# Loading and turning the own rows of three blocks inside the first block's loads

### Which function is being tuned?

```python
# x [4096, 128], adj [4096, 4096], evals [4096], t [1], float32
coefs  = exp(-evals * clip(t, 1e-8))[:, None]
x_spec = einsum('nk,nc->kc', adj, x)              # adj transposed, times x
h      = einsum('nk,kc->nc', adj, coefs * x_spec)
out    = layernorm(x + h, axis=-1)                # eps 1e-5, no scale, no shift
```

### What does the change do?

The first loads now come in the order 0, own rows of block 1, 1, own rows of block 2, 2, own rows of block 3, 3; then the rest in the old order. The own rows of blocks 1 to 3 are turned there. The turned tiles of block 1 are split at once; those of blocks 2 and 3 are copied from PSUM to a new buffer `aside` (even tiles by ScalarE, odd ones by VectorE) and split when their block is on. As up to four blocks are now being summed at a time, the sums of blocks 2 and 3 lie in two of the four banks of `turn_ps`, and turning has the two others until block 3 ends. The ring has eight places; `x` is loaded into `aside` and into `y_sb`/`s_sb` (now one buffer), no longer into the ring's last places, and the given turned copies go to `aside`. The second piece of `x` is shorter (tiles 4 to 7), and tiles 8 to 15 come behind it, ahead of load 1. Two chunks, not five, are followed by the two unread matmuls. From block 4 on the turning stands two chunks later in its block.

```diff
-RAW = 10
+RAW = 8
+ASIDE = 2
 SPLIT = 7
 AHEAD = 4
...
-X_SLOTS = 2
...
+EARLY = [1, 2, 3]
+PARKED = [2, 3]
...
+ASIDE_OF = {2: 0, 3: 1, 6: 0, 7: 1, LAST: 0}
+ASIDE_BEFORE = {6: 2, 7: 3, LAST: 6}
+ORDER = [0, own_load(1), 1, own_load(2), 2, own_load(3), 3]
+ORDER += [load for load in range(FIRST_LOAD[1], LOADS) if load not in ORDER]
...
-X_PIECES = [(0, 4), (4, 16), (16, 24), (24, 32)]
-X_AHEAD_OF = [(0, 0), (0, LOAD // 2), (2, 0), (3, 0)]
+X_PIECES = [(0, 4), (4, 8), (8, 16), (16, 24), (24, 32)]
+X_AHEAD_OF = [(0, 0), (0, LOAD // 2), (1, 0), (2, 0), (3, 0)]
...
+BEGIN = [min(c for c in range(CHUNKS) if block_of_chunk(c) == b) for b in range(BLOCKS)]
+END = [max(c for c in range(CHUNKS) if block_of_chunk(c) == b) + 1 for b in range(BLOCKS)]
...
+            kt = FIRST_KT[b] + j
+            if b == 0:
+                add("turn", CHUNKS_OF[0][-1], kt)
+                add("evict", own + j, kt)
+            elif b in EARLY:
+                add("turn", own + 1 + j, kt)
+                add("park" if b in PARKED else "evict", own + j, kt)
+            elif b not in GIVEN:
+                add("turn", own + 2 + j, kt)
+            if b >= 1 and (b in PARKED or b not in EARLY):
+                at_end = CHUNKS - AHEAD + (kt - FIRST_KT[AT_END[0]]) // 2
+                add("evict", at_end if b in AT_END else END[b - 1] + 13 + j, kt)
...
+        aside = sb("aside", [P, ASIDE, LOAD])
...
+            if first >= 24:
+                return ys_sb[:, (first - 24) * C:(end - 24) * C]
+            return aside[:, first // 16, first % 16 * C:(first % 16 + end - first) * C]
...
+        def turn_bank(kt):
+            return turn_ps[:, kt % 2 if block_of_kt(kt) <= max(EARLY) else kt % OT]
...
+        def parked_there(sequencer, kt):
+            n = kt - FIRST_KT[PARKED[0]] + 1
+            sequencer.wait_ge(parked_by_act, (n + 1) // 2)
+            if n >= 2:
+                sequencer.wait_ge(parked_by_dve, n // 2)
+        def y_bank(b):
+            return turn_ps[:, b, :WIDTHS[b]] if b in PARKED else y_ps[:, b % 2, :WIDTHS[b]]
...
+            def load_turned(b):
+                if b in ASIDE_BEFORE:
+                    sp.wait_ge(at_lo_ready, FIRST_KT[ASIDE_BEFORE[b] + 1])
+                width = OWN * WIDTHS[b] // P
+                k = GIVEN.index(b)
+                sp.dma_start(aside[:, ASIDE_OF[b], :width], adj_turned[k][:, :width]).then_inc(turned_loaded[k], 16)
+            for at, number in enumerate(ORDER):
                 if at >= RAW:
-                    gone, left = ARRIVALS[at - RAW]
-                    if gone == "turned":
-                        sp.wait_ge(at_lo_ready, FIRST_KT[left + 1])
-                    else:
-                        sp.wait_ge(a_lo_ready, CHUNKS_THROUGH[left])
-                        b = block_of_load(left)
-                        if left == own_load(b) and b not in GIVEN:
-                            sp.wait_ge(turned, turned_through(FIRST_KT[b + 1] - 1))
-                if kind == "turned":
-                    width = OWN * WIDTHS[number] // P
-                    sp.dma_start(raw[:, at % RAW, :width], adj_turned[GIVEN.index(number)][:, :width]).then_inc(whole_loaded(kind, number)[0], 16)
-                    continue
+                    left = ORDER[at - RAW]
+                    sp.wait_ge(a_lo_ready, CHUNKS_OF[left][-1] + 1)
+                    b = block_of_load(left)
+                    if left == own_load(b) and b not in GIVEN:
+                        sp.wait_ge(turned, FIRST_KT[b + 1])
...
+                b = block_of_load(number)
+                if b in GIVEN and b not in AT_END and number == own_load(b):
+                    load_turned(b)
+            for b in AT_END:
+                load_turned(b)
...
+            def park(kt):
+                act.wait_ge(turned, kt + 1)
+                act.wait_ge(x_lo_ready, 4 if ASIDE_OF[block_of_kt(kt)] == 0 else 6)
+                act.activation(set_aside(kt), turn_bank(kt), ACT.Copy).then_inc(parked_by_act, 1)
...
+            def park(kt):
+                dve.wait_ge(turned, kt + 1)
+                dve.wait_ge(x_hi_ready, 4 if ASIDE_OF[block_of_kt(kt)] == 0 else 6)
+                dve.tensor_copy(set_aside(kt), turn_bank(kt)).then_inc(parked_by_dve, 1)
...
-                if c == FIRST_CHUNK[b] and b >= 2:
-                    pe.wait_ge(y_copied, b - 1)
+                if c == BEGIN[b] and b > max(EARLY):
+                    pe.wait_ge(y_copied, b - 3 if b < max(EARLY) + 3 else b - 1)
...
-                if kt >= OT:
+                if b > max(EARLY) + 1:
                     pe.wait_ge(at_lo_ready, kt - OT + 1)
+                elif b > max(EARLY):
+                    pe.wait_ge(y_copied, max(EARLY) + 1)
+                    parked_there(pe, FIRST_KT[b] - 1)
+                elif kt >= 2 and block_of_kt(kt - 2) in PARKED:
+                    parked_there(pe, kt - 2)
+                elif kt >= 2:
+                    pe.wait_ge(at_lo_ready, kt - 2 + 1)
                 for u in range(OT):
                     start = u * WIDTHS[b] + j * P
-                    last = pe.transpose(turn_ps[:, kt % OT, u * P:(u + 1) * P],
-                                        raw[:, place("adj", own_load(b)), start:start + P], ident[:])
+                    last = pe.transpose(turn_bank(kt)[:, u * P:(u + 1) * P],
...
-                if c < FIRST_CHUNK[1] // 2 + 1:
+                if c < 2:
                     for i in range(2):
                         pe.matmul(yt_ps[:], x_hi[:, 0], x_hi[:, :XT].rearrange("p n c -> p (n c)"), start=True, stop=True)
-                if c == FIRST_CHUNK[1] // 2:
+                if c == END[0] - 1:
```

More of the change, by code:

```diff
@@ L56, with own_load @@
 OWN_AT = [0] + [4] * 7 + [0]
+def own_load(b):
+    return FIRST_LOAD[b] + OWN_AT[b]
+EARLY = [1, 2, 3]
+PARKED = [2, 3]
 GIVEN = [6, 7, LAST]
 AT_END = [LAST - 1, LAST]
[L63 to L69, removed]
+ASIDE_OF = {2: 0, 3: 1, 6: 0, 7: 1, LAST: 0}
+ASIDE_BEFORE = {6: 2, 7: 3, LAST: 6}
+ORDER = [0, own_load(1), 1, own_load(2), 2, own_load(3), 3]
+ORDER += [load for load in range(FIRST_LOAD[1], LOADS) if load not in ORDER]
 PIECE_TABLE = []
@@ L75 @@
     PIECE_TABLE += [(_load, _start, _size) for _start in range(0, LOAD, _size)]
-X_PIECES = [(0, 4), (4, 16), (16, 24), (24, 32)]
-X_AHEAD_OF = [(0, 0), (0, LOAD // 2), (2, 0), (3, 0)]
+X_PIECES = [(0, 4), (4, 8), (8, 16), (16, 24), (24, 32)]
+X_AHEAD_OF = [(0, 0), (0, LOAD // 2), (1, 0), (2, 0), (3, 0)]
 CHUNK = 1024
 CHUNK_TABLE = []
-for _load in range(LOADS):
+CHUNKS_OF = {}
+for _load in ORDER:
     _sizes = [CHUNK // 2, CHUNK // 2, CHUNK] if _load == 0 else [CHUNK // 2] * 4 if _load == LOADS - 1 else [CHUNK] * 2
+    CHUNKS_OF[_load] = range(len(CHUNK_TABLE), len(CHUNK_TABLE) + len(_sizes))
     CHUNK_TABLE += [(_load, sum(_sizes[:_i]), _size) for _i, _size in enumerate(_sizes)]
 CHUNKS = len(CHUNK_TABLE)
-CHUNKS_THROUGH = [sum(entry[0] <= load for entry in CHUNK_TABLE) for load in range(LOADS)]
-FIRST_CHUNK = [sum(entry[0] < load for entry in CHUNK_TABLE) for load in FIRST_LOAD]
 def block_of_load(load):
@@ L100, in block_of_chunk @@
     return block_of_load(CHUNK_TABLE[c][0])
-def own_load(b):
-    return FIRST_LOAD[b] + OWN_AT[b]
+BEGIN = [min(c for c in range(CHUNKS) if block_of_chunk(c) == b) for b in range(BLOCKS)]
+END = [max(c for c in range(CHUNKS) if block_of_chunk(c) == b) + 1 for b in range(BLOCKS)]
 def group_of_load(load):
@@ L122 @@
 for _load in range(1, FIRST_LOAD[1]):
-    X_SPLIT_AT[CHUNKS_THROUGH[_load - 1]] = [2 * _load, 2 * _load + 1]
-def turned_through(kt):
-    return sum(block_of_kt(k) not in GIVEN for k in range(kt + 1))
+    X_SPLIT_AT[CHUNKS_OF[_load][0]] = [2 * _load, 2 * _load + 1]
+NEG_T_AT = 3
+COEF_AT = END[0]
 def plan():
-    beside = {name: {} for name in ("turn", "evict", "copy_y", "turn_y", "scale", "high", "low", "second")}
+    beside = {name: {} for name in ("turn", "park", "evict", "copy_y", "turn_y", "scale", "high", "low", "second")}
     def add(name, c, what):
@@ L138, in plan @@
     for b in range(BLOCKS):
-        after, tiles = FIRST_CHUNK[b + 1], WIDTHS[b] // P
-        own = CHUNKS_THROUGH[own_load(b)]
+        after, tiles = END[b], WIDTHS[b] // P
+        own = CHUNKS_OF[own_load(b)][0]
         for j in range(tiles):
[L142 to L145, removed]
+            kt = FIRST_KT[b] + j
[10 more added lines that the diff above has]
+                add("evict", at_end if b in AT_END else END[b - 1] + 13 + j, kt)
         if b == LAST:
@@ L180, in heat_layernorm @@
         at_lo = sb("at_lo", [P, TURNED, OWN], F32R)
-        y_sb = sb("y_sb", [P, WIDE])
-        s_sb = sb("s_sb", [P, WIDE])
+        ys_sb = sb("ys_sb", [P, 2 * WIDE])
+        y_sb = ys_sb[:, :WIDE]
+        s_sb = ys_sb[:, WIDE:]
         s_hi = sb("s_hi", [P, 2, WIDE], F32R)
@@ L194, in heat_layernorm @@
         o_sb = s_sb
-        out_sb = y_sb[:].rearrange("p (u c) -> p u c", u=OT)
+        out_sb = y_sb.rearrange("p (u c) -> p u c", u=OT)
         stats = sb("stats", [P, OT, 6])
```

(94 more changed lines are left out.)

### What did one profiled run look like?

One profiled execution on the slowest core, in us unless ns is written; L12 is line 12 of the kernel. 1 busy time (PEld: TensorE's weight loads), 2 busy tenths in 40 slices (PEclk: granted clock), 3 DMA queues, 4 the chain that ended last, 5 costly groups with the idle time before them and its releaser, 6 DMA issues.

```text
span 238.3 us, 3818 instructions; the slowest of 8 cores (237.1 to 238.3 us)
## 1 busy us (share of the span) xinstructions
PE 225.1 (94%) x1108; PEld 186.2 (78%) x1108; DVE 187.2 (79%) x205; ACT 162.2 (68%) x200; POOL 0.7 (0%) x6
## 2 busy tenths in 40 slices
PE   4589899999999999999999999999999999999991
PEld 3579867888877888888888888888888888889960
DVE  1358698778989798888888985996778996977814
ACT  3279676668867796668766873985667984766612
POOL 1000000000000000000000000000000000000000
PEclk9999999999999999999999999999999999999998
DMA  5999999999999999999999999999999999997001
GB/s 127 302 323 334 329 329 351 342 333 333 340 337 344 340 331 342 341 336 334 320 341 334 333 344 347 319 345 342 353 330 341 329 344 316 323 326 255 8 0 45
DMA packets 11395, 72.35 MB, mean 304 GB/s; under 512 B 1520, under 2 KB 1776, under 8 KB 3184
## 3 DMA queue, kind: packets, MB, share of 16 engines
q1 hardware_dynamic: 10944, 71.96, 90.1%
q10 hardware_dynamic: 432, 0.15, 0.2%
HBM read 71.84 MB, written 0.26 MB: 303 GB/s over the span
## 4 chain that ended last, share of the span: by engine, by line
PE 67%; DMA 22%; DVE 4%; SPq 3%; ACT 2%; issue 2%; DVEq 0%; ACTq 0%
DMA raw<-adj 22%; PE y_ps L527 18%; PE y_ps L524 18%; PE y_ps L523 18%; PE o_ps L565 3%; PE turn_ps L548 3%; PE o_ps L569 3%; PE o_ps L566 3%; DVE a_lo L443 2%; SPq L337 2%; ACT a_hi L368 1%; PE yt_ps L558 1%; SPq L336 1%; DVE stats L490 0%; DVE s_lo L467 0%
## 5 line engine op out<-in xcount | busy, mean ns | idle before, releaser
L443 DVE TENSOR_TENSOR a_lo<-raw,a_hi 128x1024 fp32r<-128x1024 f32 (+1 forms) x131 | 151.6, 1196 | 27.6 <-ACT a_hi L368 26.8
L368 ACT ACTIVATE a_hi<-raw 128x1024 fp32r<-128x1024 f32 (+1 forms) x131 | 129.3, 1032 | 40.9 <-DMA raw<-adj 35.8
L523 PE MATMUL y_ps<-a_hi,x_hi 128*128 128x512 f32 (+1 forms) x288 | 106.9, 377 | 4.9 <-ACT a_hi L368 4.9
L524 PE MATMUL y_ps<-a_hi,x_lo 128*128 128x512 f32 (+1 forms) x288 | 104.9, 370 | 0.0
L527 PE MATMUL y_ps<-a_lo,x_hi 128*128 128x512 f32 (+1 forms) x288 | 81.5, 372 | 0.6 <-DVE a_lo L443 0.3
L523 PEld LDWEIGHTS y_ps<-a_hi,x_hi 128*128 128x128 f32 x288 | 55.4, 192 | 15.7 <-issue 7.1
L524 PEld LDWEIGHTS y_ps<-a_hi,x_lo 128*128 128x128 f32 x288 | 55.6, 193 | 8.5
L527 PEld LDWEIGHTS y_ps<-a_lo,x_hi 128*128 128x128 f32 x288 | 51.3, 192 | 12.1 <-issue 3.6
L392 ACT ACTIVATE s_hi<-s_sb 128x512 fp32r<-128x512 f32 (+1 forms) x9 | 5.2, 583 | 17.8 <-DVE s_sb L460 17.8
L448 DVE TENSOR_TENSOR at_lo<-turn_ps,at_hi 128x512 fp32r<-128x512 f32 x22 | 15.0, 684 | 0.0
L460 DVE TENSOR_TENSOR s_sb<-yt_ps,coef 128x512 f32<-128x512 f32 (+1 forms) x9 | 5.7, 631 | 11.1 <-PE yt_ps L558 11.1
(11 more groups left out here) (38 smaller groups left out, 57.2 us busy)
## 6 DMA issues: line engine op xcount, KB each, us to landing
raw<-adj SPq DMA_DIRECT2D x62, 1024.0 KB, 23.5
raw<-adj_turned SPq DMA_DIRECT2D x2, 1024.0 KB, 24.5
raw<-adj SPq DMA_DIRECT2D x2, 512.0 KB, 7.9
raw<-x SPq DMA_DIRECT2D x2, 512.0 KB, 14.3
raw<-adj SPq DMA_DIRECT2D x4, 256.0 KB, 20.1
raw<-x SPq DMA_DIRECT2D x1, 768.0 KB, 8.3
raw<-adj_turned SPq DMA_DIRECT2D x1, 512.0 KB, 22.5
raw<-x SPq DMA_DIRECT2D x1, 256.0 KB, 3.7
```

Source lines behind the costliest of these rows:

```text
L368: act.activation(split_chunk(a_hi, c), raw_chunk(c), ACT.Copy).then_inc(a_hi_ready, 1)
L443: dve.tensor_tensor(split_chunk(a_lo, c), raw_chunk(c), split_chunk(a_hi, c).bitcast(F32), ALU.subtract).then_inc(a_lo_ready, 1)
L523: pe.matmul(y, x_hi[:, n], hi[:, columns], start=c == FIRST_CHUNK[b] and i == 0, stop=False)
L524: pe.matmul(y, x_lo[:, n], hi[:, columns], start=False, stop=False)
```

### What were the times without the change?

| what | value |
|---|---|
| median of three runs | 239.63 us |
| the profiled execution | 239.86 us, span of its slowest core 238.3 us |
| TensorE (PE) busy | 225.1 us, 94% |
| VectorE (DVE) busy | 187.2 us, 79% |
| ScalarE (ACT) busy | 162.2 us, 68% |
| moved by DMA | 72.35 MB, mean 304 GB/s |
| chain that ended last | PE 67%, DMA 22%, DVE 4%, DMA issue 3%, ACT 2% |

### Faster or slower?

New time over old: 0.994, so faster.

The kernel after took 238.65 us (median of 20 runs, 237.51 to 240.22), the kernel before 240.13 us beside it (20 runs): ratio 0.994, 95% interval 0.9925 to 0.9955. In a second comparison on one chip, the same pair took 237.92 and 239.68 us: 0.9922 (0.9902 to 0.9942). The time is that of the slowest core.

| kernel, where compared | median core | slowest core | slowest above median |
|---|---|---|---|
| before, second comparison | 237.55 | 238.10 | 0.6 |
| after, second comparison | 235.40 | 236.20 | 0.9 |
| after, first comparison | 235.45 | 236.95 | 1.6 |

What follows compares the result with a forecast made beforehand. Loads were taken to bound the kernel until about 40 us, then TensorE, with loads mattering again at 66 us. The terms -1.8 + 0.4 gave about -1.4 us: 238.3 us, range 236.7 to 240.4 us.

Steps and rivals of the forecast that it cites:

- The landing at 66 us as the limit: Load landing at 66.1 us reaches TensorE at 72.4 us; only block 3's turning leaves the path behind it, 1.8 us.
- four turnings of 0.44 us: Block 3's turning, gone from the path behind the landing at 66.1 us: 4 x 0.44 = 1.8 us won.
- The loads now stay the limit for another block: Loads bound the kernel one block longer and TensorE meets small waits; about 0.4 us taken off the gain.
- Idle time filled in block 0: Early transposes fill TensorE's waits of 0.66 and 0.40 us; with dropped unread matmuls some 2.5 us won by 42 us.
- the way to the other side: Block 0: VectorE falls behind, two banks hold TensorE; 4 us lost, 1.8 us won, about 241.8 us; slower 0.18.
- VectorE's room: Idle 1.7 us from 30 to 42 us, 3.0 us from 42 to 60 us, absorbs its extra copies (2.7 us), but late.
- Eight places: Ring of eight places instead of ten holds about 25 us of transfer; no starved queue expected.

### Why was the prediction right, and where it was not?

**The size.** Forecast was 1.4 us faster, measured 1.5 us (240.13 to 238.65 us) and 1.8 us in a second comparison (239.68 to 237.92 us). The main cause is that TensorE turned the own rows of blocks 1 to 3 early, and so no longer had that work to do behind the landings of loads that held it until 72 us. Before, TensorE lost 1.37 us to waits between 45 us and the first chunk of load 30 (mean of eight cores); after, it lost nothing there that can be measured, and reached that chunk 2.4 us sooner. On a typical core, with block 3 loaded and turned in its old place and all else of the change kept, 1.05 us was gained (median core 238.15 us beside 239.2 us of the kernel before); with block 3 early too, and the unread matmuls as many as before, 1.8 us (237.4 us, same chip). The time goes by the slowest core. There the first of these two kernels gained nothing (241.48 us beside 241.57 us, ratio 0.9993, 0.9963 to 1.0024) and the second 1.0 us (240.57 us, 0.9961, 0.9939 to 0.9982). These intervals overlap, so what block 3 alone is worth to the slowest core isn't shown; it is for the typical core. The shares of blocks 1 and 2 and of the rest of the change (the given turned copies in a buffer of their own, the later turning from block 4 on) in the 1.05 us were not separated.

**The landing at 66 us as the limit.** The prediction read from the chain that a load landing at 66.1 us reached TensorE at 72.4 us, so that only what is taken from behind it counts: four turnings of 0.44 us. That held where it was tested. Dropping three pairs of unread matmuls ahead of it, alone, gave nothing (241.46 against 241.57 us), and so did a sooner start from smaller first pieces of x (241.63 us). Each early block moves the last landing that matters on, with less work left behind it: on the chip of these runs it was at 67.7 us with no block early, at 70.9 us with two and at 75.4 us with three and all the unread matmuls, each on the slowest core of the profile. What the forecast didn't see is that most cores leave this limit altogether, so that more than the 1.8 us is won there. Here the Trainium skill agrees (Perfetto Trace Analysis, Optimization Strategy): it says that a kernel with several regimes, in which the most contended engine changes, may gain from interleaving them; in this trace the regimes are loads first and TensorE later, and turning moved into the first is what gave the typical core its 1.8 us.

**"The loads now stay the limit for another block": true of some cores only.** This was the 0.4 us that the prediction took off. On the slowest core of the first profile of the kernel after no load landing behind 20 us is on the chain, and from 31.3 us TensorE is dense. On the three slowest cores of another execution a landing between 73 and 87 us was still on it, on the five others none behind 28 us. The median core gained 2.15 us (237.55 to 235.40 us) where 1.4 us was forecast, and the slowest core, whose span stood 0.6 us above the median core before, stood 0.9 to 1.6 us above it after. That the two differences cancel to 1.5 us is in part luck: the prediction had neither.

**Idle time filled in block 0: wrong.** The prediction had TensorE win back its idle time up to 42 us, 0.66 and 0.40 us, and 2.5 us in all by then. TensorE waits longer there now, 0.99 and 1.41 us in the same stretches, and over eight cores the loss from 18 to 30 us rose from 1.18 to 4.38 us. By 45 us it was 0.7 us ahead and not 2.5 us. The prediction named this danger as the way to the other side: VectorE, with copies, evictions and the split of x together, keeps the two banks occupied. It priced it at 4 us, and the rise of 3.2 us is near that; what did not hold is that such a loss adds to the time. The two waits for a bank on the slowest core are 0.81 and 1.41 us. With each turning one chunk later TensorE lost 1.8 us less in this stretch, and the time fell by 0.26 us, which can't be told from nothing; part of the rest is seen to come back as loss behind 30 us. VectorE's room was looked for from 30 to 60 us; it ran short before, between 21.2 and 29.8 us, where VectorE is busy for 8.09 of 8.58 us.

**Eight places: the prediction expected no starved queue, and some cores had one.** On the slowest core of the kernel after the rate fell to 302 GB/s from 160 to 180 us, where it was 340 GB/s with ten places, and TensorE did not wait. But in two other kernels with eight places, on a chip with slower loads, four of sixteen cores had a landing behind 150 us on their chain, among them the slowest core of the kernel with only two blocks early, which lost 1.2 us to a copy that landed at 224.9 us; none of 24 cores with ten places had one. With seven places the kernel took 240.63 us against 237.92 us on one chip, more than the whole gain. The margin was judged from the size of the ring in transfer time; in this kernel a place with own rows is also held until they are turned. How much of the slowest core's lag behind the median core the eight places cause was not tried: a ring of ten with the early turning, or of eight without it, was not run.

**The start.** That TensorE would lose 1.9 us less up to 18 us was not foreseen. With only x's pieces changed the third chunk ended 1.4 us sooner, but only 0.4 us less was lost up to 18 us, and the kernel gained nothing (ratio 1.0008). Which part of the change gives the rest was not tested.

### What carries over to other kernels?

Find the last landing on the chain of waits and count what work stands behind it: what moves ahead of that point shortens the kernel, and work dropped ahead of it came back here as waiting or as matmuls at half rate. When such a move succeeds, the limit can go to another engine on most cores and stay on the slow ones, as it did here, so read the slowest core and the median core separately. Before a ring of buffers is shortened to pay for it, try one place less than planned: the step from eight to seven cost 2.7 us here. The busy share of TensorE on the slowest core gave no warning; the share and rate of the DMA did (0.92 and 302 GB/s with eight places), and so did late landings on single cores.

### What did the runs show of the hardware?

TensorE ran its first matmuls at half rate while the clock column of the stretch read 1.00, so that at the start the distances tell the rate and the column does not. In the kernel before (core 1), matmuls of 256 columns start 0.21 us apart, which is 256 columns at 1.2 GHz; the stretch and two of its matmuls:

```profile
13.60:17.20 3.60, 3.52 (x14) 3.34 (x15) 2.81 (x5) 2.42 (x4) 0.00 (x0) 1.00 0.99 354
14.24 0.41 PE L523 MATMUL y_ps<-a_hi,x_hi 128*128 128x256 f32 x1
14.46 0.41 PE L524 MATMUL y_ps<-a_hi,x_lo 128*128 128x256 f32 x1
```

In the kernel after (core 3) they start 0.12 us apart, which is the 2.4 GHz level, from 12.8 us on; these are from a little later:

```profile
21.77 0.28 PE L580 MATMUL y_ps<-a_hi,x_hi 128*128 128x256 f32 x1
21.89 0.28 PE L580 MATMUL y_ps<-a_hi,x_hi 128*128 128x256 f32 x1
```

When the full rate came for good differed by core: between 11 and 14 us in the profile of the kernel after, between 11 and 18 us on seven cores of the kernel before, and on its core 4 the matmuls still started 0.21 us apart at 18.9 us. It was not for good in every kernel: with the fewer unread matmuls alone, core 1 waited for 2.14 us, up to 26.9 us, and had a granted clock of 0.50 from 26.7 to 30.0 us, with matmuls of 256 columns 0.21 us apart. The Trainium skill (TensorE: Matmul & The Clock Gate, Part 1) states that the start-to-start distance is N over 1.2 GHz cold and N over 2.4 GHz plus some 2.5 ns warm, which an estimate by that page puts at 213 and 109 ns for 256 columns; the trace has 0.21 us and 0.12 us, so it agrees with the first and is a tenth above the second.

One chip moved the loads more slowly than others: 331 to 334 GB/s from 30 to 70 us in the kernel with fewer unread matmuls, against 336 to 341 GB/s for the kernel before in its profile on a second chip and 340 to 345 GB/s for the kernel after on a third. The kernel before took 241.6 us on the first and 239.7 us on the third, which is more than the change is worth, so kernels are compared on one chip.
